# Context attentions with the division moved to the value projection, a recurrence by halves, and keys fetched earlier

**Trace summary.** The page is one execution under the profiler, slowest core; times in us unless marked ns, Lnnn a source line. Parts: engine busy times, 40 slices in busy tenths (PEclk is TensorE's granted clock), DMA queues, the critical chain, the costliest instruction groups (busy, mean ns, idle before and its releaser), DMA issues. The chain is left out here.

```text
span 2487.8 us, 43407 instructions
## 1 busy us (share of the span) xinstructions
PE 2147.6 (86%) x15168; PEld 1795.9 (72%) x15168; DVE 1478.7 (59%) x3265; ACT 1185.5 (48%) x2419; POOL 469.2 (19%) x381
## 2 busy tenths in 40 slices
PE   4767999999886986359899999986989999999878
PEld 1645999999554863148599999954758998987567
DVE  6444877777334442551477777733446777776356
ACT  1234676676323431221476666632336666665244
POOL 2213212220012310000221221110322222210034
PEclk9788999999976997579899999995999999999779
DMA  4252101000002223412201010002121101000022
GB/s 195 60 204 93 41 28 42 27 27 0 34 11 85 83 106 151 173 53 102 77 31 39 28 41 27 0 2 79 63 83 41 42 28 41 27 14 1 11 67 81
DMA packets 32324, 145.41 MB, mean 58 GB/s; under 512 B 3760, under 2 KB 9136, under 8 KB 28848
## 3 DMA queue, kind: packets, MB, share of 16 engines
q1 hardware_dynamic: 32176, 143.53, 16.2%
HBM read 126.90 MB, written 13.90 MB: 57 GB/s over the span
## 5 line engine op out<-in xcount | busy, mean ns | idle before, releaser
L1098 DVE TENSOR_TENSOR pTl<-ps,pTh 128x512 fp32r<-128x512 f32 (+1 forms) x768 | 438.9, 584 | 114.3 <-ACT pTh L1014 113.4
L1014 ACT ACTIVATE pTh<-ps 128x512 fp32r<-128x512 f32 (+1 forms) x768 | 356.9, 519 | 195.1 <-PE ps L902 184.9
L589 PE MATMUL ps<-pTh,ch 128*128 128x256 f32 (+1 forms) x1248 | 383.3, 307 | 9.7 <-DVE pTl L1098 5.3
L590 PE MATMUL ps<-pTl,ch 128*128 128x256 f32 (+1 forms) x1248 | 348.7, 279 | 0.0
L591 PE MATMUL ps<-pTh,cl 128*128 128x256 f32 (+1 forms) x1248 | 348.3, 279 | 0.0
L589 PE MATMUL ps<-cTh,qh 128*128 128x512 f32 (+2 forms) x768 | 276.9, 361 | 15.2 <-POOL ql L856 8.0
L591 PE MATMUL ps<-cTh,ql 128*128 128x512 f32 (+2 forms) x768 | 269.1, 350 | 0.0
L590 PE MATMUL ps<-cTl,qh 128*128 128x512 f32 (+2 forms) x768 | 268.8, 350 | 0.0
L1085 DVE TENSOR_REDUCE top<-ps 128x1 f32<-128x802 f32 x192 | 189.4, 987 | 116.7 <-PE ps L591 116.7
L589 PEld LDWEIGHTS ps<-pTh,ch 128*128 128x128 f32 (+1 forms) x1248 | 235.1, 188 | 26.1 <-DVE pTl L1098 25.8
L590 PEld LDWEIGHTS ps<-pTl,ch 128*128 128x128 f32 (+1 forms) x1248 | 235.8, 189 | 0.1
(11 more groups left out here) (332 smaller groups left out, 3896.3 us busy)
## 6 DMA issues: line engine op xcount, KB each, us to landing
w<-l1f_w_in SPq DMA_DIRECT2D x16, 1024.0 KB, 9.0
raw<-ctxT_in SPq DMA_DIRECT2D x16, 801.0 KB, 4.3
raw<-ctx_in SPq DMA_DIRECT2D x14, 832.0 KB, 4.5
wg<-l0f_guide_in SPq DMA_DIRECT2D x10, 704.0 KB, 4.9
z<-ctx_in SPq DMA_DIRECT2D x8, 832.0 KB, 12.8
z<-z SPq DMA_DIRECT2D x8, 832.0 KB, 11.3
c<-ctx_in SPq DMA_DIRECT2D x8, 832.0 KB, 9.2
zT<-zT SPq DMA_DIRECT2D x8, 801.0 KB, 14.3
```

The costliest lines, as they stand in the source:

```text
L589: pe.matmul(out, high, moving_high, start=start, stop=False)
L590: pe.matmul(out, high, moving_low, start=False, stop=False)
L1014: nc.scalar.activation(pTh[0:w, PARTS[g][0]:PARTS[g][0] + n, slot, :], ps[0:w, turned_bank[slot][g], 0:n * P].rearrange("p (k r) -> p k r" ...
L1098: dve.tensor_tensor(pTl[0:w, at, slot, :], ps[0:w, turned_bank[slot][g], 0:n * P].rearrange("p (k r) -> p k r", r=P), pTh[0:w, at, slot, : ...
```

**Starting point.**

| | before |
|---|---|
| time, median of 3 (lowest to highest) | 2496.91 us (2496.58 to 2503.9) |
| profiled execution, its span | 2489.59 us, 2487.8 us |
| TensorE busy over the span | 2147.6 us, 86% |
| VectorE, ScalarE, GpSimd busy | 1478.7, 1185.5, 469.2 us |
| 1240 to 1600 us (in a context attention): TensorE, VectorE, ScalarE busy, of 360 us | 356.09, 282.21, 243.22 us |
| granted clock in that stretch | 1.00 |
| 1008 to 1060 us (recurrence): TensorE, VectorE, ScalarE busy, of 52 us | 13.58, 32.74, 9.86 us |

**Computes.**

```python
# cross attention, 16 heads (layers 0, 2, 3); layer 1 has one head of width 256
a = softmax(q @ k.T * scale)          # 64 x 1601 per head and batch
o = a @ v                             # v = context @ wv, per head
# recurrence (layer 1), per channel, over 64 steps
ww = u + kt
p = maximum(pp, ww)
e1 = exp(pp - p); e2 = exp(ww - p)
y = (e1 * aa + e2 * vt) / (e1 * bb + e2)
ww2 = pp + w
p2 = maximum(ww2, kt)
e1b = exp(ww2 - p2); e2b = exp(kt - p2)
aa, bb, pp = e1b * aa + e2b * vt, e1b * bb + e2b, p2
```

**Modification.** In the context attentions the sums of exponents of all 64 units are kept in one tile `sums`; the diagonal, the spreading product, the copy of its result and the multiplication of each couple are gone, and VectorE stores the undivided values from PSUM. `late_values` replaces the projection: it adds and inverts the sums, turns them to rows, spreads them by head with two float32r products per block, and multiplies each projected block. The one-head attention has a tile for each of the four pairs; two are fetched during the experts before it, two at its start. The recurrence is one block in which the two halves of the channels follow one another, with products, ScalarE and GpSimd beside VectorE.

```diff
@@ cross_attention
-                        def spread_shares(c, k, v):
-                            pe.wait_ge(diag_ready, 2 * c + 2)
-                            pe.wait_ge(low_kept, 4 * v + 2)
-                            pe.matmul(spread_psum, ones[:], diag[:, k], start=True, stop=True).then_inc(spread_ready, 1)
...
-                                                 accum_out=total[:, slot, half:half + 1])\
+                                                 accum_out=sums[:, bass.ds(2 * v + half, 1)])\
...
-                        def keep_shares(c, early):
...
-                            nc.scalar.activation(share[:], spread_psum, ACT.Copy).then_inc(spread_kept, 1)
...
-                            dve.tensor_tensor(value[:], value_psum, share[:], ALU.mult).then_inc(value_kept, 1)
+                        def store(c, batch, k):
+
                             dve.wait_ge(value_ready, c + 1)
...
+                                dve.tensor_copy(dst, src).then_inc(value_kept, 1)
...
+        def late_values(wv, q, oT, dh, sums, beta=None):
...
+                        def product(m):
+                            if m >= 4:
+                                pe.wait_ge(taken, m - 3)
+                            for j in range(per):
+                                h = per * m + j
+                                last = pe.matmul(ps[dh * j:dh * j + dh, m % 4, :], wv[:, h * dh:h * dh + dh], q[:, h, :],
+                                                 start=True, stop=True)
+                            last.then_inc(products, 1)
+
+                        def spread(m):
+                            if m >= 2:
+                                pe.wait_ge(shares_kept, m - 1)
+                            rows = heads[:, m * P:(m + 1) * P]
+                            pe.matmul(ps[:, 4 + m % 2, :], rows, rh[:], start=True, stop=False)
+                            pe.matmul(ps[:, 4 + m % 2, :], rows, rl[:], start=False, stop=True).then_inc(spread_ready, 1)
...
+                        for b in range(B):
+                            for e in range(2):
+                                last = pe.matmul(ps[32 * e:32 * e + 32, 6, b * S:b * S + S], inverse[:, b, :],
+                                                 ident[:, e * S:e * S + S], start=True, stop=True)
...
+                        for m in range(M):
+                            dve.wait_ge(products, m + 1)
+                            dve.wait_ge(shares_kept, m + 1)
+                            dve.tensor_tensor(oT[:, m, :], ps[:, m % 4, :], share[:, m % 2, :], ALU.mult).then_inc(taken, 1)
...
@@ experts, on the queue of the DMA, after the first fetches of weights
+                        if fetch_ahead is not None:
+                            fetch_ahead(sp)
...
@@ one-head attention
-                        for p in range(HELD, PAIRS):
-                            sp.wait_ge(value_ready, p - HELD + 1)
-                            fetch(sp, p)
...
-                            pe.wait_ge(landed[p % HELD], 64 * (p // HELD + 1))
+                            pe.wait_ge(landed[p], 64)
...
+                for p in range(2, B // 2):
+                    context.hold(p, tmp)
+                    context.fetch(nc.sync, p)
...
@@ recurrence, VectorE (ScalarE has the exponents and ramps, GpSimd the products with v and r)
+                            dve.wait_ge(k_kept, c + 1)
+                            link(dve.tensor_tensor_scan(top[:, c, 1:N + 1], fall[:, c, :], k[:, c, :], 0.0, ALU.add, ALU.max))
+                            dve.tensor_tensor(new[:, c, :], k[:, c, :], top[:, c, 1:N + 1], ALU.subtract).then_inc(chain, 1)
...
-                        link(dve.tensor_tensor(den[:, :, 0:N], den[:, :, 0:N], boost, ALU.add))
-                        link(dve.tensor_tensor(boost, boost, v[:], ALU.mult))
-                        link(dve.tensor_tensor(num[:, :, 0:N], num[:, :, 0:N], boost, ALU.add))
-                        link(dve.reciprocal(keep[:], den[:, :, 0:N]))
-                        link(dve.tensor_tensor(keep[:], keep[:], r[:], ALU.mult))
-                        link(dve.tensor_tensor(keep[:], keep[:], num[:, :, 0:N], ALU.mult))
...
+                            link(dve.tensor_tensor(den[:, c, 0:N], den[:, c, 0:N], e_new[:, c, :], ALU.add))
+                            link(dve.reciprocal(keep[:, c, :], den[:, c, 0:N]))
```

More of the change, by code:

```diff
@@ L633, in scores @@
                                     last = pe.matmul(ps[rows, n, 0:w], q[:, 2 * p * S + half * S:2 * p * S + half * S + S],
[L634 removed]
+                                                     keysT[p][:, half, n * BANK:n * BANK + w], start=True, stop=True)
                                 if n == 1:
@@ L657, in values @@
                                     rows = slice(half * S, half * S + S)
-                                    last = pe.matmul(ps[rows, 6, 0:CD], probsT[0:w, k, rows], c[0:w, p % HELD, half, k, :],
+                                    last = pe.matmul(ps[rows, 6, 0:CD], probsT[0:w, k, rows], keys[p][0:w, half, k, :],
                                                      start=(k == 0), stop=(k == KCH - 1))
@@ L786, in context_keys, with cross_attention @@
                 yield ContextKeys(cTh, cTl, ch, cl, raw, fetch_keysT, fetch_keys)
-        def cross_attention(q, scale, context, affine=None):
+        def cross_attention(q, scale, context, sums, gain=None):
             PER, UNITS = H // 2, H
@@ L1153, in _ @@
                         last = STEPS * UNITS - 1
[L1154 to L1162, removed]
-        def experts(guide, down, count, hidden, combine, bias=False, norm=True):
+                        for g in range(4):
+                            low(g, last, 1)
@@ new lines, in _, with finish @@
+                        store(STEPS * COUPLES - 1, B - 1, 3)
+        def late_values(wv, q, oT, dh, sums, beta=None):
+            per = P // dh
+            M, PAIRS = H // per, H // 2
+            names = ("cleared", "added", "inverted", "products", "rows_ready", "rows_high", "rows_low", "heads_ready",
+                     "spread_ready", "shares_kept", "taken", "column_ready", "column_kept")
+            with ExitStack() as own, signals(nc, *names) as \
+                    (cleared, added, inverted, products, rows_ready, rows_high, rows_low, heads_ready,
+                     spread_ready, shares_kept, taken, column_ready, column_kept):
+                inverse = sb("inverse", [P, B, 32], where=own)
+                rh, rl = (sb(n, [2 * 32, N], F32R, own) for n in ("rh", "rl"))
+                heads = sb("heads", [2 * 32, H * dh], F32R, own)
+                share = sb("share", [P, 2, N], where=own)
+                column = sb("column", [P, M], where=own)
+                halves = sums[:].rearrange("p (b j h) -> p b j h", b=B, h=2)
+                rows_psum = ps[0:2 * 32, 6, :]
+                with nc.Block() as block:
+                    @block.gpsimd
+                    def _(pool):
+                        pool.memset(inverse[:], 0.0).then_inc(cleared, 1)
+                        pick = ident[0:2 * 32, 0:2 * 32].rearrange("p (e j) -> p j e", e=2)[:, 0:PAIRS, :]
+                        pool.tensor_copy(heads[:].rearrange("p (j e d) -> p j e d", e=2, d=dh),
+                                         pick.unsqueeze(3).broadcast_to([2 * 32, PAIRS, 2, dh])).then_inc(heads_ready, 1)
+                    @block.tensor
+                    def _(pe):
+                        def product(m):
[12 more added lines that the diff above has]
+                            pe.matmul(ps[:, 4 + m % 2, :], rows, rl[:], start=False, stop=True).then_inc(spread_ready, 1)
+                        product(0)
+                        product(1)
+                        pe.wait_ge(inverted, 1)
+                        for b in range(B):
+                            for e in range(2):
+                                last = pe.matmul(ps[32 * e:32 * e + 32, 6, b * S:b * S + S], inverse[:, b, :],
+                                                 ident[:, e * S:e * S + S], start=True, stop=True)
+                        last.then_inc(rows_ready, 1)
+                        if beta is not None:
+                            for m in range(M):
+                                last = pe.matmul(ps[:, 7, m:m + 1], wv[:, m * P:m * P + P], beta, start=True, stop=True)
+                            last.then_inc(column_ready, 1)
+                        for m in range(2, M):
+                            product(m)
+                            if m == 2:
+                                pe.wait_ge(heads_ready, 1)
+                                pe.wait_ge(rows_low, 1)
+                            spread(m - 2)
+                        spread(M - 2)
+                        spread(M - 1)
+                    @block.scalar
+                    def _(act):
+                        act.wait_ge(rows_ready, 1)
+                        nc.scalar.activation(rh[:], rows_psum, ACT.Copy).then_inc(rows_high, 1)
+                        if beta is not None:
```

(152 more changed lines are left out.)

208 lines of the change are left out of this document (59 added, 149 removed).

**Effect.** Run time went down by 3.2%.

| | before | after |
|---|---|---|
| time, median (lowest to highest) | 2498.97 us (2496.58 to 2503.9) | 2418.49 us (2412.03 to 2425.39) |
| ratio, 95% interval | | 0.9676 (0.9643 to 0.9709) |
| span of the profiled execution | 2487.8 us | 2410.3 us |
| TensorE, VectorE, ScalarE, GpSimd busy | 2147.6, 1478.7, 1185.5, 469.2 us | 2120.8, 1379.3, 1126.1, 485.6 us |

The account below looks back on a forecast made before the run. TensorE was taken to set the time in the context attentions, busy 356 of 360 us. Product 41, waits 3, one-head attention 19 and recurrence 27, less 15 for projections, gave 75 us saved: 2422 us, range 2402 to 2446.

Parts of the forecast that it names:

- The spreading product: Context attentions: taking this product out frees TensorE 0.43 us in each of 96 couples, 41 us in all.
- The waits on VectorE: Context attentions: waits shortened by dropping VectorE's sums, reciprocals and diagonals and ScalarE's copies, counted as 3 us more gain.
- The value projection: After each context attention: added products, copies, multiplies, sums and inverses cost 5 us each, 15 us in all.
- The one-head attention: Its two waits for keys, 9.6 and 10.1 us, go with four buffers; 19 us gained after allowing for transposed probabilities.
- The early keys: Experts before the one-head attention: their weights could queue behind 6.5 MB of early keys, costing a few us.
- The recurrence: One VectorE chain of 61 us: working by halves, with ScalarE and GpSimd helping, leaves about 34 us, 27 saved.
- The feared slowing by GpSimd: In the recurrence: GpSimd could slow VectorE, costing a few us.
- The other side: Context attentions paced by ScalarE and VectorE: 41 us turn into waits, projections and fetches cost 60 more; 2510 us; slower 0.02.

**Why the prediction was right, and which of its terms were wrong.**

The kernel took 2418.49 us for the forecast 2422, and the net gain of 75 us was nearly met. That it came so close is luck in part: the waits on VectorE and the one-head attention gave some 29 us more than forecast, and the projections, the experts, the recurrence and the remaining stages took some 27 us more.

- **The spreading product.** The forecast took 0.43 us for each of 96 couples, 41 us. With the product alone put back on TensorE the period of a couple (from one couple's first score product to the next one's) grew from 12.032 to 12.465 us, 0.433, or 41.6 us. This is the largest single cause of the gain, and it was read rightly from the distance between two starts.
- **The waits on VectorE: the term that was mis-sized.** The forecast counted 3 us for waits that vanish with VectorE's and ScalarE's work; the attentions gained 65.9 us, 24 us more than the product. It argued that work taken from VectorE alone is worth nothing while TensorE is busy for 356 of 360 us. That step failed. With only VectorE's additions, reciprocals and diagonals put back the attentions took 1212.8 us for 1180.2 and the kernel 2444.48 us. They stand in VectorE's order between subtractions that free what TensorE needs next. With product and small instructions together the period was 12.645 us, 0.180 more than with the product alone: 17 us of the 24. At most 0.047 us a couple, 4.5 us, are left for ScalarE's copies, the scaling and the second store, and some 2 us lie outside the regular couples.
- **What part of it was GpSimd's.** Before, 39 additions of two columns lasted up to 1.28 us, for 0.15, because they ended only with GpSimd's long subtraction. With the addition given one tensor operand none was held, but the attentions of the old kernel fell by only 2.2 us, its period by 0.052 us or 5 us in all, and its median by 10 us (5.5 to 14.5 by the 95% interval). The same edit in the new kernel with the small instructions put back took 8 of 33 us off the attentions. The hold was real and was not the main cause.
- **The value projection.** Forecast +15 us, measured +19.9: 6.3, 9.2 and 5.8 us became 12.9, 17.6 and 10.7. The blocks follow one another every 1.67 us, with four head products (two in the second attention) and two spreading products; the old stage needed 0.9 us.
- **The clock behind it, not foreseen.** In the new projection behind the first attention TensorE was busy for 8.33 of 12.9 us (3.68 of 6.3 us before), and then the granted clock was 0.77 from 618.4 to 636.9 us, where it had been 1.00; that stretch took 18.5 us for 14.4. After the second attention it was 22.8 us at 0.90 for 21.0 at 1.00. The rows of the first, before and after (stretch, its length, busy time of TensorE, its weight loads, VectorE, ScalarE and GpSimd, then the granted clock):

```profile
633.80:648.20 14.40, 11.44 (x49) 7.73 (x49) 6.44 (x20) 5.29 (x14) 0.00 (x0) 1.00 0.01 1
618.40:636.90 18.50, 15.54 (x49) 10.11 (x49) 6.44 (x20) 5.28 (x14) 0.00 (x0) 0.77 0.00 1
```

  All six kernels with the new projection show this: in the 14.4 us behind their three projections the granted clock was 0.55 to 0.90, for 1.00 in both with the old one. What in the projection lowers it was not tried. A later stretch of this one execution is another matter: 15.5 us for 10.8, at 0.58 for 0.86. The same products took 10.7 to 11.0 us in the other five kernels with the new projection, so those 4.7 us, of the 11.6 us that the remaining stages lost, are not the projection's.
- **The one-head attention.** Forecast 19 us, measured 26.5. Both waits for keys, 9.6 and 10.1 us, went. That the clock is higher where TensorE no longer stops was missed: the third and fourth blocks of scores took 2.92 us each, for 5.12 and 5.22 us behind those waits, and the first 2.92 for 5.61.
- **The early keys.** The forecast named the risk that the experts' weights queue behind 6.5 MB of keys and put "a few us" on it, outside its sum. ScalarE waited 10.7 us for the fifth expert's weights, one interval between experts was 21.6 us for 12.7, and the experts lost 8.6 us. The wait:

```profile
820.80 1.38 ACT L1337 ACTIVATE wgh<-wg 128x1408 fp32r<-128x1408 f32 x1 [10.71 <-DMA wg<-l0f_guide_in]
```

  Fetched at the start of the one-head attention instead, the experts were as fast as before, yet the kernel took 2421.12 us, the same: with sixteen transfers issued in a row TensorE stood still for 9.9 us before its next block.
- **The recurrence.** Forecast 34 us left and 27 saved; its chain on VectorE took 36.0 us and 25.2 were saved. The feared slowing by GpSimd was there: the two `den` scans took 4.42 us for 2.34, the two `num` scans 3.33 for 2.34, and one product 1.52 for 0.69, 3.9 us in all.
- **The other side.** The attention as a loop paced by ScalarE and VectorE, with 2510 us, did not come. TensorE's period fell by all of the product's time.

The main cause, outright, of the 77.5 us between the two profiled executions: 41.6 us of TensorE's time and 24 us more left the context attentions, 17 of them shown to be waits behind VectorE's small instructions; 52 us left the one-head attention and the recurrence; and 40 us came back, 19.9 in the projections, 8.6 at the experts and 11.6 elsewhere, much of it at a lower clock.

**What to carry to other kernels.**

An engine that is busy for 99% of a stage can still owe 1 to 2% to another engine (here 17 to 24 of 1246 us); read the idle time in its own rows by releaser, look at what stands ahead of the releaser in its order, however short, and price it by putting it back, as the idle time shows only part. Small instructions between two that another engine waits for are not free, and moving them to one batch at the end pays, if the batch with the stops it brings stays short (here +19.9 us, and in one trace some 6 more at a lower clock right behind it). An early fetch moves a wait and can cost as much at the new place; look at which transfer stands next on that queue.

**What the runs showed of the hardware that was not expected.**

- A VectorE addition of two columns in SBUF lasted until GpSimd's subtraction ended, up to 1.28 us for 0.15; with one column as a scalar operand it took 0.205 us and was never held. The 0.055 us more are the price of that form.
- A scan on VectorE with two tensors in SBUF is held by GpSimd's products in the same way, 4.42 us for 2.34 for two; each held scan ended 1.08 us after GpSimd's product, and one alone takes 1.17 us.
- In one trace, issuing 0.8 MB transfers on one queue slowed from 0.34 to 0.88 us each for the first twelve to 1.64 to 1.70 us each for the next four.
- The granted clock fell behind each of the new projections, to 0.55 to 0.90 over 14.4 us in six kernels, and stayed at 1.00 behind the old ones in two.
